# A Fourier mixer on eight cores: first mixing layer and last transform in f16 pairs, 64 outputs as two column tiles

## The edit

- Stage C: weights and x are split into f16 pairs instead of fp32r pairs; its 12 matmuls for t1 and t2 become 6 of 512 columns for t1 and 12 of 256 columns with 64 output partitions each for t2: two kx go to partitions 0 to 63, the other two to partitions 64 to 127. ReLU and rest of t2 are done in two halves each, and two DMAs per chunk copy each half of t2_high to the other 64 partitions; D waits for them.
- Stage F: u and its table are split into f16 pairs. The rest of u moves from POOL (one group of an image: DVE) to DVE for all groups. The table is no longer scaled for each image; the scale is applied in add_x.
- The bias rows of stage C move from x (ACT, per image) to the weights (DVE, per image); there are 19 fills at the start instead of 10, two small loads more on ACT's queue and two more tables.

```diff
-        high = [sb(f"high{i}", [P, 2, CK * P], F32R) for i in range(2)]
-        rest = [sb(f"rest{i}", [P, 2, CK * P], F32R) for i in range(2)]
+        high = [sb(f"high{i}", [C + 1, 2, CK * P], F16) for i in range(2)]
+        rest = [sb(f"rest{i}", [C, 2, CK * P], F16) for i in range(2)]
+        u_hi = [sb(f"u_hi{i}", [P, CK * P], F16) for i in range(GROUP_BANKS)]
+        u_lo = [sb(f"u_lo{i}", [P, CK * P], F16) for i in range(GROUP_BANKS)]
...
+        def first_half(k):
+
+            return (len(CHUNKS[k]) + 1) // 2
+
+        def t2_modes(k, i):
+
+            half = first_half(k)
+            at = i if i < half else SECOND + i - half
+            return slice(at * P, (at + 1) * P)
+
+        def t2_halves(k):
+
+            half, m = first_half(k), len(CHUNKS[k])
+            return [(slice(0, O_ROW), 0, half), (slice(O_ROW, P), SECOND, m - half)]
+
+        def twice_count(n, k):
+
+            return 32 * (n * ((NCH + 1 - k % 2) // 2) + k // 2 + 1)
...
+            def repeat_t2(n, k):
+
+                sp.wait_ge(o_high, 3 * (n * NCH + k + 1))
+                for rows, at, m in t2_halves(k):
+                    other = slice(P - rows.stop, P - rows.start)
+                    cols = slice(at * P, (at + m) * P)
+                    sp.dma_start(t2_high[k % 2][other, cols], t2_high[k % 2][rows, cols]).then_inc(t2_twice[k % 2], 16)
...
+                for k in range(NCH):
+                    repeat_t2(n, k)
...
-            def rest_u(n, g):
-                q = g % GROUP_BANKS
-
-                pool.wait_ge(u_high, n * GROUPS + g + 1)
-                nc.gpsimd.tensor_tensor(rest[q % 2][:, q // 2, :], us[q].rearrange("p c h -> p (c h)"),
-                                        high[q % 2][:, q // 2, :].bitcast(F32),
-                                        ALU.subtract).then_inc(u_ready, 1)
...
-                for t, o in enumerate(o_banks(k)):
-                    cols = slice(t * P, (t + 1) * P)
-                    terms = [(w1_high[:, 0, cols], hi[0:C + 1, 0, 0:m * P]),
-                             (w1_rest[:, 0, cols], hi[0:C + 1, 0, 0:m * P]),
-                             (w1_high[0:C, 1, cols], hi[0:C, 1, 0:m * P]),
-                             (w1_rest[0:C, 1, cols], hi[0:C, 1, 0:m * P]),
-                             (w1_high[0:C, 0, cols], lo[0:C, 0, 0:m * P]),
-                             (w1_high[0:C, 1, cols], lo[0:C, 1, 0:m * P])]
-                    for q, (w, v) in enumerate(terms):
-                        last = nc.tensor.matmul(o[:, 0:m * P], w, v, start=q == 0, stop=q == len(terms) - 1)
-                    last.then_inc(c_done, 1)
+                terms = [(w1_high, slice(0, C + 1), 0, hi), (w1_rest, slice(0, C + 1), 0, hi),
+                         (w1_high, slice(0, C), 1, hi), (w1_rest, slice(0, C), 1, hi),
+                         (w1_high, slice(0, C), 0, lo), (w1_high, slice(0, C), 1, lo)]
+                t1, t2 = o_banks(k)
+                for q, (w, rows, part, v) in enumerate(terms):
+                    last = nc.tensor.matmul(t1[:, 0:m * P], w[rows, part, 0:P], v[rows, part, 0:m * P],
+                                            start=q == 0, stop=q == len(terms) - 1)
+                last.then_inc(c_done, 1)
+
+                half = first_half(k)
+                for q, (w, rows, part, v) in enumerate(terms):
+                    for o, first, end in ((slice(0, O_ROW), 0, half), (slice(O_ROW, P), half, m)):
+                        last = nc.tensor.matmul(t2[o, 0:(end - first) * P], w[rows, part, P:P + O_ROW],
+                                                v[rows, part, first * P:end * P],
+                                                start=q == 0, stop=q == len(terms) - 1)
+                last.then_inc(c_done, 1)
             def stage_d(n, k):
                 pe.wait_ge(o_ready, n * NCH + k + 1)
+                pe.wait_ge(t2_twice[k % 2], twice_count(n, k))
...
-                        modes = slice((k0 + i) * P, (k0 + i + 1) * P)
-                        terms = [(t1_high[k % 2], w2_t1_high), (t1_high[k % 2], w2_t1_rest),
-                                 (t2_high[k % 2], w2_t2_both), (t1_rest[k % 2], w2_t1_high),
-                                 (t2_rest[k % 2], w2_t2_bias)]
+                        modes, t2 = slice((k0 + i) * P, (k0 + i + 1) * P), t2_modes(k, k0 + i)
+                        terms = [(t1_high[k % 2][:, modes], w2_t1_high), (t1_high[k % 2][:, modes], w2_t1_rest),
+                                 (t2_high[k % 2][:, t2], w2_t2_both), (t1_rest[k % 2][:, modes], w2_t1_high),
+                                 (t2_rest[k % 2][:, t2], w2_t2_bias[0 if k0 + i < first_half(k) else 1])]
                         for q, (v, w) in enumerate(terms):
-                            last = nc.tensor.matmul(o[:, i], v[:, modes], w[:].rearrange("p (r c) -> p r c", r=2),
+                            last = nc.tensor.matmul(o[:, i], v, w[:].rearrange("p (r c) -> p r c", r=2),
...
-                if g == 0:
-
-                    pe.wait_ge(g_ready, n + 1)
-
-                pe.wait_ge(*u_split(n, g))
+                pe.wait_ge(u_ready, n * GROUPS + g + 1)
                 if g >= 2:
                     pe.wait_ge(added, n * GROUPS + g - 1)
                 q = g % GROUP_BANKS
-                hi, lo = high[q % 2][:, q // 2, :], rest[q % 2][:, q // 2, :]
-                nc.tensor.matmul(d_bank[g % 2], gw_high[:], hi, start=True, stop=False)
-                nc.tensor.matmul(d_bank[g % 2], gw_rest[:], hi, start=False, stop=False)
-                nc.tensor.matmul(d_bank[g % 2], gw_high[:], lo, start=False, stop=True).then_inc(f_done, 1)
+                nc.tensor.matmul(d_bank[g % 2], gw_high[:], u_hi[q][:], start=True, stop=False)
+                nc.tensor.matmul(d_bank[g % 2], gw_rest[:], u_hi[q][:], start=False, stop=False)
+                nc.tensor.matmul(d_bank[g % 2], gw_low[:], u_lo[q][:], start=False, stop=True).then_inc(f_done, 1)
...
-            def bias_rows(n):
-
-                act.wait_ge(scale_ready, n + 1)
-                if n == 0:
-                    act.wait_ge(set_once, FILLS)
-                else:
-
-                    act.wait_ge(f_done, n * GROUPS)
-                for h in high:
-                    last = nc.scalar.activation(h[C:C + 1, 0, :], one[C:C + 1, :].broadcast_to([1, CK * P]),
-                                                ACT.Copy, scale=y_scale[n % 2][C:C + 1, :])
-                last.then_inc(bias_row, 1)
...
-                for t, o in enumerate((t1_high, t2_high)):
-
-                    act.wait_ge(c_done, 2 * (n * NCH + k) + t + 1)
-                    nc.scalar.activation(o[k % 2][:, 0:m * P], o_banks(k)[t][:, 0:m * P], ACT.Relu).then_inc(o_high, 1)
+                t1, t2 = o_banks(k)
+                act.wait_ge(c_done, 2 * (n * NCH + k) + 1)
+                nc.scalar.activation(t1_high[k % 2][:, 0:m * P], t1[:, 0:m * P], ACT.Relu).then_inc(o_high, 1)
+
+                act.wait_ge(c_done, 2 * (n * NCH + k) + 2)
+                for rows, at, m in t2_halves(k):
+                    nc.scalar.activation(t2_high[k % 2][rows, at * P:(at + m) * P], t2[rows, 0:m * P],
+                                         ACT.Relu).then_inc(o_high, 1)
...
-                nc.scalar.activation(high[q % 2][:, q // 2, :], us[q].rearrange("p c h -> p (c h)"),
-                                     ACT.Copy).then_inc(u_high, 1)
-
-            for dst, src in ((b2_rows[O_ROW:O_ROW + 1, :], b2), (b2_rows[96:97, :], b2)):
+                nc.scalar.activation(u_hi[q][:], us[q].rearrange("p c h -> p (c h)"),
+                                     ACT.Copy, scale=1 / SPLIT).then_inc(u_high, 1)
...
-            def scale_g(n):
-
-                if n == 0:
-                    dve.wait_ge(tables_in, 16 * TABLES)
-                nc.vector.tensor_scalar(gw_high[:], gw[:], back[n % 2], None, ALU.mult).then_inc(g_high, 1)
-                dve.wait_ge(g_high, n + 1)
-                nc.vector.scalar_tensor_tensor(gw_rest[:], gw[:], back[n % 2], gw_high[:].bitcast(F32),
-                                               ALU.mult, ALU.subtract).then_inc(g_ready, 1)
...
-            def rest_u(n):
-
-                dve.wait_ge(u_high, n * GROUPS + 1)
-                nc.vector.tensor_tensor(rest[0][:, 0, :], us[0].rearrange("p c h -> p (c h)"),
-                                        high[0][:, 0, :].bitcast(F32), ALU.subtract).then_inc(u_ready_vector, 1)
+            def rest_u(n, g):
+
+                dve.wait_ge(u_high, n * GROUPS + g + 1)
+                q = g % GROUP_BANKS
+                if g >= GROUP_BANKS:
+
+                    dve.wait_ge(f_done, n * GROUPS + g - GROUP_BANKS + 1)
+                nc.vector.scalar_tensor_tensor(u_lo[q][:], u_hi[q][:], -SPLIT, us[q].rearrange("p c h -> p (c h)"),
+                                               ALU.mult, ALU.add).then_inc(u_ready, 1)
...
-                for t, (o, hi, rows) in enumerate(((t1_rest, t1_high, P), (t2_rest, t2_high, O_ROW))):
-
```

(132 more changed lines are left out.)

10 lines of the change are left out of this document (2 added, 8 removed).

## The program it belongs to

```python
xs = jnp.fft.rfft2(x, axes=(1, 2))                   # 128 x 65 modes, 8 heads of 96 channels
o1r = relu(xr @ w1[0] - xi @ w1[1] + b1[0])
o1i = relu(xi @ w1[0] + xr @ w1[1] + b1[1])
o2r = o1r @ w2[0] - o1i @ w2[1] + b2[0]
o2i = o1i @ w2[0] + o1r @ w2[1] + b2[1]
out = irfft2(softshrink(o2r, 0.01) + 1j * softshrink(o2i, 0.01)) + x
```

## Baseline

| | us |
|---|---|
| median of three runs | 910.49 |
| lowest, highest | 908.15, 922.59 |
| span of the profiled execution, slowest core (7) | 908.6 |
| spans of the eight cores in it | 894.0 to 908.6 |
| busy: PE, PE weight load, DVE, ACT, POOL | 825.3, 724.9, 617.9, 522.5, 282.6 |

### One profiled run, no edit

The page is one execution under the profiler, slowest core; times in us unless marked ns, Lnnn a source line. Parts: engine busy times, 40 slices in busy tenths (PEclk is TensorE's granted clock), DMA queues, the critical chain, the costliest instruction groups (busy, mean ns, idle before and its releaser), DMA issues.

```text
span 908.6 us, 17347 instructions; the slowest of 8 cores (894.0 to 908.6 us)
## 1 busy us (share of the span) xinstructions
PE 825.3 (91%) x7064; PEld 724.9 (80%) x7064; DVE 617.9 (68%) x1229; ACT 522.5 (58%) x953; POOL 282.6 (31%) x226
## 2 busy tenths in 40 slices
PE   2789999999998888899998988889999898898997
PEld 1788888888897777798888877778889787777886
DVE  0676999734486898943458799983437789895344
ACT  3867877532377876733247887653235665674322
POOL 1004434033412343223330343303331143331334
PEclk9878888755999999965579999995559999996559
DMA  8920000001262000001139000000112000000113
GB/s 263 260 70 1 1 2 1 1 36 71 105 254 94 1 1 2 1 1 70 70 122 280 17 1 1 1 2 35 71 70 106 1 1 1 1 2 1 71 70 140
DMA packets 11125, 52.30 MB, mean 58 GB/s; under 512 B 1987, under 2 KB 2501, under 8 KB 11046
## 3 DMA queue, kind: packets, MB, share of 16 engines
q1 hardware_dynamic: 11042, 51.19, 15.9%
q10 hardware_dynamic: 4, 0.00, 0.0%
HBM read 26.02 MB, written 25.17 MB: 56 GB/s over the span
## 4 chain that ended last, share of the span: by engine, by line
PE 52%; DVE 32%; ACT 12%; DMA 2%; issue 1%; SPq 1%; POOL 0%; POOLq 0%; ACTq 0%
DVE spec L992 12%; PE banks L542 8%; PE banks L426 8%; PE banks L543 7%; PE banks L544 7%; PE banks L561 5%; ACT high L707 5%; PE banks L495 4%; ACT spec L737 4%; PE banks L563 4%; PE banks L562 4%; DVE t_rest L968 3%; DVE room L968 3%; DMA tile<-x 2%; DVE spec L980 2%; PE banks L523 2%
## 5 line engine op out<-in xcount | busy, mean ns | idle before, releaser
L542 PE MATMUL banks<-gh_high,spec 128*128 128x63 f16 (+1 forms) x768 | 198.6, 277 | 4.4 <-DVE spec L992 4.4
L402 POOL TENSOR_TENSOR rest<-room,high 128x512 fp32r<-128x512 f32 x92 | 118.3, 1289 | 247.6 <-ACT high L758 247.6
L543 PE MATMUL banks<-gh_rest,spec 128*128 128x63 f16 (+1 forms) x768 | 194.8, 266 | 0.0
L544 PE MATMUL banks<-gh_low,spec 128*128 128x63 f16 (+1 forms) x768 | 194.6, 266 | 0.0
L542 PEld LDWEIGHTS banks<-gh_high,spec 128*128 128x128 f16 x768 | 157.0, 204 | 39.5 <-issue 34.3
L1014 DVE TENSOR_TENSOR tile<-tile,banks 128x512 f32<-128x512 f32 x96 | 66.0, 688 | 167.8 <-PE banks L563 167.8
L393 POOL TENSOR_TENSOR rest<-room,high 96x512 fp32r<-96x512 f32 (+1 forms) x64 | 84.5, 1337 | 260.0 <-ACT high L697 146.4
L758 ACT ACTIVATE high<-room 128x512 fp32r<-128x512 f32 x96 | 62.2, 647 | 177.2 <-DVE room L1008 177.0
L543 PEld LDWEIGHTS banks<-gh_rest,spec 128*128 128x128 f16 x768 | 158.5, 206 | 0.0
L544 PEld LDWEIGHTS banks<-gh_low,spec 128*128 128x128 f16 x768 | 152.6, 199 | 0.0
L992 DVE SCALAR_TENSOR_TENSOR spec<-spec 128x384 f16<-128x384 f16 (+2 forms) x144 | 125.7, 914 | 34.2 <-ACT spec L737 33.5
(11 more groups left out here) (138 smaller groups left out, 1874.6 us busy)
## 6 DMA issues: line engine op xcount, KB each, us to landing
tile<-x SPq DMA_DIRECT2D x32, 768.0 KB, 14.2
out<-tile SPq DMA_DIRECT2D x31, 768.0 KB, 3.3
out<-tile SPq DMA_DIRECT2D x3, 256.0 KB, 3.2
spec<-w SPq DMA_DIRECT2D x1, 194.0 KB
spec<-w SPq DMA_DIRECT2D x1, 192.0 KB
mir<-mirror SPq DMA_DIRECT2D x1, 128.0 KB, 7.6
fx<-f_x SPq DMA_DIRECT2D x1, 64.0 KB, 10.8
gw<-g_w SPq DMA_DIRECT2D x1, 64.0 KB, 15.8
```

The lines of the kernel that those rows point to most:

```text
L402: nc.gpsimd.tensor_tensor(rest[q % 2][:, q // 2, :], us[q].rearrange("p c h -> p (c h)"), high[q % 2][:, q // 2, :].bitcast(F32), ALU.subt ...
L542: nc.tensor.matmul(o[:, c, cols], hi, gh_high[:, cols], start=True, stop=False)
L543: nc.tensor.matmul(o[:, c, cols], hi, gh_rest[:, cols], start=False, stop=False)
L544: last = nc.tensor.matmul(o[:, c, cols], lo, gh_low[:, cols], start=False, stop=True)
```

## Timing with the edit

The edit saved 4.5% of the run time.

| | before | after |
|---|---|---|
| median, us | 910.49 when forecast, 916.54 over four runs | 871.58 (870.84 to 871.92) |
| spans of the eight cores in the profile, us | 894.0 to 908.6 | 860.8 to 870.0 |
| mean granted clock, by core | 0.821 to 0.865 | 0.905 to 0.947 |

The ratio after to before is 0.955, with a 95% interval of 0.950 to 0.959: 4.5% faster. Some executions of any of these kernels are a few per cent slower, with a lower granted clock on one die; the ratios compare only those without that, while the medians take in all.

What follows compares the result with a forecast made beforehand. It took a DVE and ACT chain to bound the loop over chunks, and PE to be always busy in the loop over groups. Sum: 910.5 + 5 - 16 + 1 - 7 = 893.5 us; predicted 893, range 866 to 912.

Steps and rivals of the forecast that it cites:

- the open term: Loop over groups: whether fewer gaps between matmuls let PE's clock rise earlier; 7 us gain counted as likeliest.
- what C saves on TensorE becomes idle time: Loop over chunks: PE is not the bound, a DVE and ACT chain is; the saved matmuls gain nothing.
- The chain there gets longer, +5 us: Loop over chunks: rest_o for t2 in two halves, about 0.66 us instead of 0.59; about +5 us for 4 x 17 chunks.
- The DMA that copies half of C's second tile to the other partitions costs no time: Loop over chunks: the repeated half should land behind stage C of the next chunk; no time given.
- the slower outcome through it, 928 us: The repeat's DMA lands late and stalls D 0.5 us a chunk, 34 us in all; chance of slower 0.08.
- F's f16 weights shorten a group by 0.17 us, -16 us: Loop over groups: first matmul of F and start of E shrink by some 0.17 us together; -16 us for 96 groups.
- Start-up and biases, +1 us: Start-up and the bias work: claimed to add 1 us to the kernel.
- The clock rises a fifth of the possible way, -7 us: Loop over groups: a fifth of the 33 us from an earlier clock rise counted as likeliest, 7 us.
- all of the 33 us: Loop over groups: clock rising earlier for twelve groups of every image, 4 x 12 x 0.68 us.

## Review

### Why the prediction was right, and one term too small

The forecast was 893 us with a range of 866 to 912; the kernel took 871.6 us. Direction and range held, and the clock was named as the open term, but the likeliest time was 22 us too high, mainly because that term was sized at a quarter of what it was: 7 us where the traces give 28.

**The main cause** is that TensorE's clock, at 1.2 GHz for much of the loop over groups (stages E and F, the two inverse transforms), now rises to 2.4 GHz with the first of an image's 24 groups. The kernel spent a third of its time in this loop, where TensorE is always busy. Before the change the clock stood at 1.2 GHz for 356 of 553 groups with a stage E in the eight cores' traces, 3.50 us each, against 2.86 us at 2.4 GHz. After it, 3 of 520 groups did. That is 28 us a core, and the shorter matmuls of F give another 15. Stage F in f16 alone, with stage C (the first mixing layer) left as it was, took 871.3 us; the change with F put back to fp32r took 927.9 us. The kernel before took 913.4 beside both. So F's half of the change brings the whole gain.

**What made the clock rise early** is, for the larger part, that less of a group's time passes without columns streaming, and not the format itself. Leaving F in fp32r and adding a useless matmul of 192 columns to 20 of the 24 groups of each image made the kernel faster, 885.4 us beside 910.3, with 36 of 544 groups at 1.2 GHz. Keeping F in f16 and adding four matmuls of 4 columns, which last as long as their weight loads, made it slow again, 920.1 us, with 224 of 549 groups there. That isn't the whole of it: this f16 kernel had fewer columns for its time than the kernel before, and still fewer of its groups at 1.2 GHz. What f16 adds besides is open. The Trainium skill (TensorE: Matmul & The Clock Gate, What's actually happening) says that the clock is set by how busy TensorE has recently been. By that rule the late rise would not be expected from PE's row, and here the traces correct the reading: the row showed 32.00 us busy of 32 at either clock, because the record of a short matmul lasts 0.27 us and the next starts after 0.085, so the records cover all of the time though 63 or 65 columns stream in each. What it says of activity in general, the kernels with a matmul of 192 or 512 columns added bear out.

**The steps, one by one.**

- The loop over chunks (first transforms and mixing layers) is bound by VectorE (DVE) and ScalarE (ACT), and what C saves on TensorE becomes idle time: right. C shrank from 3.0 to 2.2 us a chunk, and TensorE's wait ahead of it grew from 0.90 to 1.65 us.
- The chain there gets longer, +5 us: right, with +3.2 us in this pair of profiles and 3 to 7 over all of them (464.1 to 464.3 us in the four kernels with C changed, 457.2 to 460.9 in the four with C as before). The two half-width rests of t2 cost 0.76 us instead of the 0.66 forecast, and combine grew by 0.09, but rest_z became 0.24 us shorter, which was not forecast. Why rest_z did was not tried. What the forecast didn't have is that the clock of this loop suffers from the thinner C: 36 to 48 us a core at 1.2 GHz in the four kernels with C changed, 14 to 19 in the four without. How much of the 3 to 7 us that costs was not measured.
- The DMA that copies half of C's second tile to the other partitions costs no time, and the slower outcome through it, 928 us, had a small chance: right. They land 1.9 us after issue, and D never waits for one.
- F's f16 weights shorten a group by 0.17 us, -16 us: right, 0.21 us at 2.4 GHz (2.864 to 2.649), 15 us for the groups with a stage E in them. The forecast took all 96 groups of the four images; the last ones, without a stage E, gained nothing.
- Start-up and biases, +1 us: short. Stage A between images grew from 20.2 to 21.2 us, 2.9 us in all: DVE, which has more small instructions for the bias rows in its way, now sets its end and not TensorE. With F alone in f16 it stayed at 20.2 us on the cores without a stretch at 0.81. Start-up showed no difference.
- **The clock rises a fifth of the possible way, -7 us: this is the term that was mis-sized.** It was 28 us. The forecast took 33 us, the clock high for twelve groups more of every image, and counted a fifth of it. The traces before already hinted how near the rise was: the same loop, at the same 100% busy, rose after 5 to 21 groups, at different ones in different cores and images. A state that is left at such scattered times may be near its edge, and a change that moves every group in the same direction can then move all of them across it. This is an argument in hindsight: only the outcome, 3 groups of 520, supports it. With all of the 33 us the forecast's sum would have been 868 us, inside its range, so that the range held was no luck; the share of a fifth was the miss.

What stays open: the change without F's part was 2% slower than the kernel before (927.9 us beside 913.4; interval of the ratio 1.009 to 1.031). The traces show 12 us of it in the mean of the cores: 3.2 in the loop over chunks, 4.6 in stage A, 4.6 in E and F. Yet F alone and the whole change take the same time, 871.3 and 871.6. In the profile of F alone some cores showed long stretches at a granted share of 0.81, and those ended at 877 us while others ended at 856. That the thinner stage C spares the whole change some of them fits this, but was not tried, and it doesn't spare it all: in its own profile four cores show 0.81 for most of the time from 64 to 208 us.

### What to carry to other kernels

Read the granted clock for each stretch of the kernel before costing a matmul, and don't take TensorE's busy share for activity: a loop of short matmuls behind weight loads reads as fully busy and can sit at 1.2 GHz. Where such a loop is at the low level in some images or cores and not in others, a change that removes time without streaming may be worth up to the whole difference between the two rows, and one that adds it can lose as much; which it will be, only a run tells. The stage with most matmuls to save (here C) may return nothing when a chain of VectorE and ScalarE sets its period, and its thinner work can let the clock fall there.

### What the runs showed of the hardware

- Adding work made the kernel faster: with 80 extra matmuls of 512 columns, 3 of 410 groups ran at 1.2 GHz and it took 905.2 us beside 913.4; with 80 of 192 columns, 885.4 beside 910.3.
- The short matmuls of stage E (63 or 65 columns) start every 0.085 us at 1.2 GHz and nearly the same at 2.4 GHz, so that loop gains from the clock in stage F alone: 0.63 us of a group's 3.50.
- Two matmuls of 64 output partitions, one in each half, ran at the same time: a pair of 256 columns took 0.12 us at 2.4 GHz, the time of one. The Trainium skill (TensorE: Matmul & The Clock Gate, Part 3: Packing small matmuls) says this of column tiles, and the trace agrees.
- With less for TensorE to do in a loop that it doesn't bound, its clock fell more often: 43.2 us a core at 1.2 GHz in the loop over chunks, against 17.5 with stage C as it was.
- A granted share of 0.81 appears besides 0.50 and 1.00, in the profiles before (all cores, first image) and after (four cores, first image) too. With F alone in f16 two of eight cores showed it in three stretches of about 160 us, and ended 21 us after the fastest (877.4 against 856.0).
